# Tables of f32 rows, split into three bf16 parts after the gather

## What was changed

The tables hold f32 rows of 48 values. Both node stages store their f32 result without a split (`table3` stores straight from the sums). In the edge loops VectorE makes the parts after the gather, for four tiles at once: the upper half-word of each f32 value, read in place with a stride of two, is the first part; the remainder `rest` is f32 minus that; its upper half-word is the second part; `low`, the remainder of `rest`, is written as bf16. TensorE waits for this split of the whole group, no longer for the gather of each tile, and its moving operands of the first two parts are the half-word views.

```diff
-        tab2 = dram("tab2", (P * T, PARTS * H), BF16)
-        tab3 = dram("tab3", (P * T, PARTS * H), BF16)
+        tab2 = dram("tab2", (P * T, H))
+        tab3 = dram("tab3", (P * T, H))
...
+        gatf = A1[:, 0:U * H].rearrange("p (k c) -> p k c", k=U)
+        rest = A1[:, 3500:3500 + U * H].rearrange("p (k c) -> p k c", k=U)
+        low = A1[:, 3900:3900 + U * H // 2].bitcast(BF16).rearrange("p (k c) -> p k c", k=U)
+        gath_, resth = (v.rearrange("p k c -> p (k c)").bitcast(BF16)[:, 1::2].rearrange("p (k c) -> p k c", k=U) for v in (gatf, rest))
+        split = (gath_, resth, low)
...
             def out2(it):
                 sp.wait_ge(s_n2, it * 1 + 1)
-                sp.dma_start(tab3v[:, bass.ds(it * U, U), :], stg[0][:, 0:U].rearrange("p j b c -> p j (b c)")).then_inc(s_t3, 16)
+                sp.dma_start(tab3v[:, bass.ds(it * U, U), :], acc[:, bass.ds(it * U, U), :]).then_inc(s_t3, 16)
...
-                all_gathers((tab2, tab3)[layer - 1], lambda k: gatb[:, k].rearrange("p b c -> p (b c)"), layer, free2)
+                all_gathers((tab2, tab3)[layer - 1], lambda k: gatf[:, k, :], layer, free2)
...
     # ScalarE, nodes1
-                for s in range(2):
-                    act.wait_ge(s_pa, c + s + 1)
-                    if is_reg(q) or q > 0:
-                        act.wait_ge(s_t2[s], q * 16)
-                    act.copy(stg[s][:, :, 0, :], v3(rows_[s])).then_inc(s_pb, 1)
-                for s in range(2):
-                    act.wait_ge(s_pc, c + s + 1)
-                    act.copy(stg[s][:, :, 1, :], v3(rows_[s])).then_inc(s_pd, 1)
     # ScalarE, nodes2
-                    act.copy(stg[0][:, 0:U, 0, :], acc[:, js, :]).then_inc(s_pb, 1)
...
-                    act.copy(stg[0][:, 0:U, 1, :], v3(pbuf, U)).then_inc(s_pd, 1)
...
     # TensorE, group2
                     wait(pe, s_cm[layer], n - 1)
+                    pe.wait_ge(s_sp[layer - 1], n * 1 + 1)
                     for k in range(Q):
                         pe.wait_ge(s_oh[layer], it * U + g * Q + k + 1)
-                        pe.wait_ge(s_ga[g * Q + k], it * 16 + 16 + 16 * IT * layer)
...
                                 mm = pe.matmul(psum[:, 2 * g + k // 2, at:at + H], oneh[:, g * Q + k, tile[w]],
-                                               gatb[:, g * Q + k, b, :], start=b == 0, stop=b == PARTS - 1)
+                                               split[b][:, g * Q + k, :], start=b == 0, stop=b == PARTS - 1)
...
     # VectorE, edges
+                def parts(it, g):
+                    n = it * 2 + g
+                    if layer == 0:
+                        return
+                    for k in range(Q):
+                        dve.wait_ge(s_ga[g * Q + k], it * 16 + 16 + 16 * IT * layer)
+                    if is_reg(it) or it > 0:
+                        dve.wait_ge(s_mm[layer], n * 1 - 1)
+                    tick(it)
+                    ts = slice(g * Q, g * Q + Q)
+                    link(V.tensor_tensor(rest[:, ts, :], gatf[:, ts, :], gath_[:, ts, :], ALU.subtract))
+                    V.tensor_tensor(low[:, ts, :], rest[:, ts, :], resth[:, ts, :], ALU.subtract).then_inc(s_sp[layer - 1], 1)
...
                 def body(it, w, after):
                     own.renew()
                     produce(it, 1, w)
+                    parts(it, 1)
                     js = bases(it * U, U)
                     combine(it, 0, w, js[0:Q])
                     if after is not None:
                         produce(it + 1, 0, after)
+                        parts(it + 1, 0)
                     combine(it, 1, w, js[Q:U])
                     own.renew()
                 produce(0, 0, SEGS[0][2])
+                parts(0, 0)
...
     # VectorE, chain1
-                V.tensor_tensor(v3(y), X[:, js, :], bc(sm[5]), ALU.mult).then_inc(s_pa, 1)
-                yield
-                dve.wait_ge(s_pb, c + 1)
-                V.tensor_tensor(v3(y), v3(y), stg[s][:, :, 0, :], ALU.subtract).then_inc(s_pc, 1)
-                yield
-                dve.wait_ge(s_pd, c + 1)
-                V.tensor_tensor(stg[s][:, :, 2, :], v3(y), stg[s][:, :, 1, :], ALU.subtract).then_inc(s_n1, 1)
+                wait(dve, s_t2[s], q * 16)
+                tick(q)
+                V.tensor_tensor(stg[s], X[:, js, :], bc(sm[5]), ALU.mult).then_inc(s_n1, 1)
...
     # VectorE, table3
-                dve.sem_inc(s_pa)
-                dve.wait_ge(s_pb, j + NC + 1)
-                tick(j)
-                V.tensor_tensor(v3(pbuf, U), acc[:, js, :], stg[0][:, 0:U, 0, :], ALU.subtract).then_inc(s_pc, 1)
-                yield
-                dve.wait_ge(s_pd, j + NC + 1)
-                V.tensor_tensor(stg[0][:, 0:U, 2, :], v3(pbuf, U), stg[0][:, 0:U, 1, :], ALU.subtract).then_inc(s_n2, 1)
+                dve.sem_inc(s_n2)
```

More of the change, by code:

```diff
@@ L314, in build @@
         gat = cut(U * K1).rearrange("p (k c) -> p k c", k=U)
-        gatb = gat.rearrange("p k c -> p (k c)")[:, 0:U * PARTS * H // 2].bitcast(BF16).rearrange(
-            "p (k b c) -> p k b c", k=U, b=PARTS)
+        gatf = A1[:, 0:U * H].rearrange("p (k c) -> p k c", k=U)
[3 more added lines that the diff above has]
+        split = (gath_, resth, low)
         oneh = sb("oneh", [P, U, W * P], BF16)
@@ L357, in build @@
         ybuf, sbuf_, tbuf, ubuf = (A1[:, NCOL * a:NCOL * (a + 1)] for a in range(4))
-        stg = [A1[:, 2800 + 1008 * s:3808 + 1008 * s].bitcast(BF16).rearrange("p (j b c) -> p j b c", b=PARTS, c=H)
-               for s in range(2)]
+        stg = [A1[:, 2800 + 1008 * s:2800 + 1008 * s + NCOL].rearrange("p (j c) -> p j c", c=H) for s in range(2)]
         small = [A1[:, 4900 + 16 * a:4900 + 16 * a + CH] for a in range(8)]
@@ L441, in build @@
         s_agg, s_deg, s_dst = sem("s_agg"), sem("s_deg"), sem("s_dst")
-        s_pa, s_pb, s_pc, s_pd = (sem(n) for n in ("s_pa", "s_pb", "s_pc", "s_pd"))
+        s_sp = [sem(f"s_sp{a}") for a in (2, 3)]
         s_na2, s_ntp2, s_ncp2, s_nmm2, s_nrd, s_nrd2, s_nx = (sem(n) for n in (
@@ L635, in store_a @@
                 sp.wait_ge(s_n1, c * 1 + 1)
-                sp.dma_start(tab2v[:, bass.ds(c * CH, CH), :], stg[s].rearrange("p j b c -> p j (b c)")).then_inc(s_t2[s], 16)
+                sp.dma_start(tab2v[:, bass.ds(c * CH, CH), :], stg[s]).then_inc(s_t2[s], 16)
             load_a(0, 0)
@@ L744, in body @@
                         tick(i)
-                        to = gat[:, 0, 0:K0] if r == 0 else gatb[:, 0].rearrange("p b c -> p (b c)")
+                        to = gat[:, 0, 0:K0] if r == 0 else gatf[:, 0, :]
                         pool.indirect_dma_start(to, None, table[:, :],
@@ L1061, in nodes2 @@
                     act.copy(hT[0:2 * H, :], psum[0:2 * H, 0, :]).then_inc(s_ncp, 1)
-                if in2(i - 2):
-                    act.wait_ge(s_pc, i + NC - 1)
-                    act.copy(stg[0][:, 0:U, 1, :], v3(pbuf, U)).then_inc(s_pd, 1)
                 if in2(i - 1):
@@ L1611, in residual @@
                     mine = Tally(r_dv)
-                    sizes = [(23, 8), (14, 1), (14, 1)]
+                    sizes = [(23, 8), (13, 1), (13, 1)]
                     per, perm = sizes[r]
@@ L1659, in body @@
                                 tick(i)
-                            link(V.tensor_tensor(rw[:, 0:H], gatb[:, 0, 0, :], gatb[:, 0, 1, :], ALU.add))
-                            link(V.tensor_tensor(rw[:, 0:H], rw[:, 0:H], gatb[:, 0, 2, :], ALU.add))
+                            link(V.tensor_copy(rw[:, 0:H], gatf[:, 0, :]))
                         dve.sem_inc(r_w)
```

## The program it belongs to

```python
def _L2_gnn_ref(features, src, dst, W, b):          # third layer
    ci = jax.lax.rsqrt(jnp.maximum(out_deg, 1.0))
    cj = jax.lax.rsqrt(jnp.maximum(in_deg, 1.0))
    msg = features[src] * ci[src][:, None]
    agg = jax.ops.segment_sum(msg, dst, num_segments=n) * cj[:, None]
    h = jnp.where(in_deg[:, None] > 0, agg, features)
    return jax.nn.relu(h @ W.T + b)

def _L3_gnn_ref(x, edge_index, W, b, gamma, beta):  # fourth layer
    h = x @ W
    msg = h[src] * norm[:, None]
    agg = jax.ops.segment_sum(msg, dst, num_segments=N) + b
    ...                                             # batch norm, relu

x = _layernorm(x + _L2_gnn_ref(x, src, dst, L2_gnn_W, L2_gnn_b), axis=-1)
x = _layernorm(x + _L3_gnn_ref(x, edge_index, L3_gnn_W, L3_gnn_b, L3_gnn_gamma, L3_gnn_beta), axis=-1)
```

## The kernel as it stood

| what | value |
|---|---|
| time, median of 3 runs | 3984.14 us (3984.11 to 3984.57) |
| profiled execution, own time | 3984.87 us |
| its span | 3983.1 us |
| busy: VectorE (DVE) | 2520.0 us, 63% |
| busy: TensorE matmul (PE) / weight load (PEld) | 2121.1 us, 53% / 1739.5 us, 44% |
| busy: GpSimd (POOL) | 1853.8 us, 47% |
| busy: ScalarE (ACT) | 671.2 us, 17% |
| gathers, L714, 1176 of them | 1136.5 us, 966 ns each |

### Profiler output for the unedited kernel

One profiled execution on the slowest core, in us unless ns is written; L12 is line 12 of the kernel. 1 busy time (PEld: TensorE's weight loads), 2 busy tenths in 40 slices (PEclk: granted clock), 3 DMA queues, 4 the chain that ended last, 5 costly groups with the idle time before them and its releaser, 6 DMA issues.

```text
span 3983.1 us, 65447 instructions
## 1 busy us (share of the span) xinstructions
PE 2121.1 (53%) x16733; PEld 1739.5 (44%) x16734; DVE 2520.0 (63%) x6636; ACT 671.2 (17%) x1414; POOL 1853.8 (47%) x1973
## 2 busy tenths in 40 slices
PE   3657999900177767773434134455666633445610
PEld 2446999900065555662222123344555522334310
DVE  6454555478776666773999834455777733445688
ACT  1300000055421121211222100000334400000021
POOL 0257776500088888884000177776000067777100
PEclk9755555555565676776666555555555555555865
DMA  3734443311287888983433111111000011111023
GB/s 108 249 109 117 117 122 96 91 50 52 91 144 129 147 152 157 164 154 69 154 135 140 67 29 29 28 30 24 30 36 36 36 34 29 29 29 29 6 41 55
DMA packets 549955, 332.79 MB, mean 84 GB/s; under 512 B 431336, under 2 KB 484375, under 8 KB 549880
## 3 DMA queue, kind: packets, MB, share of 16 engines
q1 hardware_dynamic: 455240, 276.22, 24.8%
q0 software_dynamic: 94080, 55.29, 11.1%
q10 hardware_dynamic: 560, 0.40, 0.0%
HBM read 195.40 MB, written 136.35 MB: 83 GB/s over the span
## 4 chain that ended last, share of the span: by engine, by line
DVE 17%; issue 16%; DMA 10%; ACT 4%; POOL 3%; PE 1%; POOLq 1%; DVEq 1%; ACTq 0%; SPq 0%
DMA A<-tab,idx 10%; POOL A L714 3%; DVE A L1794 2%; DVE A L1791 2%; DVE A L1785 1%; DVE A L1802 1%; DVE X L1802 1%; POOL idx L704 1%; PE psum L1367 1%; DVE A L2068 1%; ACT A L949 1%; DVE A L2051 1%; ACT A L1057 1%; ACT A L1064 1%; ACT X L1073 1%
## 5 line engine op out<-in xcount | busy, mean ns | idle before, releaser
L714 POOL DMA_INDIRECT A<-tab,idx x1176 | 1136.5, 966 | 397.3 <-issue 286.4
L1745 DVE TENSOR_TENSOR ACC<-ACC,psum 128x98 f32 (+5 forms) x1176 | 358.6, 305 | 695.5 <-PE psum L1319 377.3
L805 POOL DMA_INDIRECT agg<-ACC x392 | 614.0, 1566 | 157.3 <-issue 128.0
L1319 PE MATMUL psum<-A,oneh 128*128 128x48 bf16 x6960 | 430.7, 214 | 307.4 <-DMA A<-tab,idx 269.7
L1202 PE MATMUL psum<-A 128*128 128x49 f32 x2320 | 521.6, 414 | 70.4 <-DVE A L1731 45.5
L1202 PEld LDWEIGHTS psum<-A 128*128 128x128 f32 x2320 | 505.1, 331 | 86.9 <-DVE A L1731 58.7
L1319 PEld LDWEIGHTS psum<-A,oneh 128*128 128x128 bf16 x6960 | 343.8, 114 | 350.6 <-issue 203.1
L704 POOL COPY idx<-gsrc 128x4 int32 (+1 forms) x294 | 60.1, 204 | 853.1 <-DMA tab<-A 429.6
L1316 PE MATMUL psum<-oneb,oneh 128*128 128x1 bf16 x1160 | 179.4, 175 | 318.7 <-DMA A<-tab,idx 224.2
L1300 PE MATMUL psum<-ACC,ident 128*128 128x350 f32 x448 | 166.6, 540 | 246.3 <-DMA ACC<-agg 244.7
L1316 PEld LDWEIGHTS psum<-oneb,oneh 128*128 128x128 bf16 x1160 | 132.7, 114 | 361.9 <-issue 183.3
(11 more groups left out here) (287 smaller groups left out, 3664.5 us busy)
## 6 DMA issues: line engine op xcount, KB each, us to landing
agg<-A SPq DMA_DIRECT2D x196, 200.0 KB
ACC<-agg SPq DMA_DIRECT2D x112, 350.0 KB, 5.3
A<-srcrow SPq DMA_DIRECT2D x49, 512.0 KB
A<-tab,idx POOLq DMA_INDIRECT x1176, 2.5
tab<-ACC SPq DMA_DIRECT2D x49, 324.0 KB, 2.2
tabh<-oneh SPq DMA_DIRECT2D x28, 504.0 KB, 2.9
tab<-A SPq DMA_DIRECT2D x28, 504.0 KB, 2.9
tab<-A SPq DMA_DIRECT2D x49, 288.0 KB, 2.1
```

The source lines that it names most:

```text
L714: pool.indirect_dma_start(to(g * Q + k), None, table[:, :], bass.IndirectOffsetOnAxis(ap=idx[:, g, k:k + 1], axis=0)).then_inc(s_ga[g * Q ...
L805: pool.indirect_dma_start(aggs[k][:, :], bass.IndirectOffsetOnAxis(ap=tgt[o][:, k:k + 1], axis=0), osum[o][:, k, 0:C1], None, compute_op=A ...
L1319: mm = pe.matmul(psum[:, 2 * g + k // 2, at:at + H], oneh[:, g * Q + k, tile[w]], gatb[:, g * Q + k, b, :], start=b == 0, stop=b == PARTS - 1)
L1745: link(V.tensor_tensor(a, a, ps, ALU.add))
```

## Measured

New time over old: 0.9755, so faster.

The changed kernel takes 3886.65 us, median of 4 runs (3882.02 to 3889.13), against 3984.12 us before (4 runs). The ratio is 0.9755, with a 95% interval of 0.9738 to 0.9772: 97 us less. The forecast was 3870 us, within 3838 to 3908.

A forecast was written before the change was run, and what follows sets the result against it. VectorE was taken to pace the second layer's node stage, its instructions and cast waits the third layer's turns, and GpSimd both edge loops. 3984 - 45 - 87 + 18 = 3870 us, range 3838 to 3908.

The forecast's parts named there:

- predicted 45 us off: Node stage writing the third layer's table, paced by VectorE: two subtractions go per pair, 14 x 3.25, about 45 us.
- predicted 87 us off: Layer three's node stage, 49 turns: a turn falls from 8.30 to 6.45 us, 1.85 x 47, about 87 us off.
- predicted 18 us more: Both edge loops: four-window loops lose some tenths in 60 groups; with 2.5 us at each loop's end, 18 us added.
- 9.8 to 10.4 us from first gather to last matmul: Edge loops, one group: 3.8 + 2.5 + 0.9 + 2.3 to 2.9 + 0.3 us, against a buffer wanted after 10.2 us.
- a loss of some tenths: Edge loops with four windows: some tenths of a us lost in 60 groups.
- nothing of the stretches with two and three windows: Edge loops of two and three windows: they stay as before.
- The way to the other side: Edge loops: slow half-word operands or late release cost 1.2 us in each of 196 groups, 4087 us; slower 0.04.
- Smaller rows: Edge loops: smaller rows don't change GpSimd's pace of four 0.95 us gathers with 0.30 us of issue, 5.1 us a group.

The follow-up runs named there:

- the two other traces with the same loops: Changed kernel with third layer's node-stage subtractions put back without casts, 3930.33 us; changed kernel with the two casts put back on ScalarE without subtractions, 3879.26 us.

## Review

### Why the kernel became faster by 97 us

**The main cause.** The splits into three parts left the two node stages, where VectorE, working in order, sets the pace. With the split left out of the edge loops as well, the kernel takes 0.967 of the time before, and its two edge loops have their old lengths: so the node stages are worth 131 us. In the changed kernel they are 47.9 and 83.0 us shorter, and the edge loops, which now make the split, give back 22.6 and 12.4 us.

**Second layer's node stage: predicted 45 us off, measured 47.9.** Its 14 pairs of chunks lost two subtractions of 1.63 us each. 3.42 us a pair were saved. In the trace before, 3.22 us pass from the first of the two subtractions to the next pair of chunks, and the multiplication ahead of them stands 1.74 us before the first subtraction, where after the change the next pair follows it by 1.53 us: 0.21 us more. Before, then after:

```profile
2108.88 1.62 DVE L2009 TENSOR_TENSOR A<-X,A 128x672 f32<-128x672 f32 x2
...
2110.62 1.63 DVE L2012 TENSOR_TENSOR A<-A 128x672 f32<-128x672 f32 x2
...
2113.84 0.17 DVE L1980 TENSOR_SCALAR A<-psum 128x14 f32<-128x14 f32 x1
```

```profile
2100.47 1.62 DVE L2011 TENSOR_TENSOR A<-X,A 128x672 f32<-128x672 f32 x2
...
2102.00 0.16 DVE L1980 TENSOR_SCALAR A<-psum 128x14 f32<-128x14 f32 x1
```

No run put the split back in this stage alone, so its share rests on the two traces.

**Third layer's node stage: predicted 87 us off, measured 83.0.** The forecast took 6.45 us a turn, from the turns in which the pipeline still fills and no table step runs (5.91 us) and the multiplication that stays. The turn takes 6.58 us, from 8.30. Of the 1.72 us, 0.94 us are VectorE's two subtractions: with them alone put back a turn took 7.52 us. The two casts alone on ScalarE cost nothing, 6.59 us a turn. What is left, 0.78 us, appears only where both stand together: VectorE waits for a cast, and all behind it in its queue waits too. The kernel before shows this waiting at its two subtractions, L2068 and L2071, each here with the instruction ahead of it:

```profile
3002.30 0.55 DVE L1785 TENSOR_REDUCE A<-A 128x8 f32<-128x384 f32 x1
3003.40 0.56 DVE L2068 TENSOR_TENSOR A<-ACC,A 128x384 f32<-128x384 bf16 x1 [0.55 <-ACT A L1057]
...
3004.34 0.16 DVE L1788 TENSOR_SCALAR A<-A 128x8 f32<-128x8 f32 x1
3004.53 0.56 DVE L2071 TENSOR_TENSOR A<-A 128x384 bf16<-128x384 f32 x1
```

The first subtraction starts 1.10 us behind the instruction ahead of it, the second 0.19 us; with the subtractions put back without casts these were 0.46 and 0.07 us. That is 0.64 and 0.12 us, together 0.76 of the 0.78 us. Over the stage, 78.1 us were saved from the first turn's start to the last's, less than 1.72 us in each of 48 turns since the pipeline fills in the first, and 4.8 us behind the last turn's start. The forecast's 6.45 us was 0.13 us too low.

**Edge loops: predicted 18 us more, measured 35.0; this term was half of what it should have been.** These 17 us make up nearly all of the distance between the forecast of 3870 us and the 3886.65 us measured; the forecast's range was wide enough for it. Its mechanism held. TensorE used to work on each tile when its gather landed. Now it waits until all four tiles have landed and VectorE has split them, and runs the matmuls of the group in one burst; the buffer of the group comes free later, and GpSimd, which sets the pace at 5.1 us a group, wants it after 10.2 us. Of the predicted 18 us, 5 us stood at the two loops' ends, and 5.1 us were measured there, from the last gather's issue to the end of the last combine. The other 13 us were gathers held back, and these measured 30.2 us between the first and the last gather of the two loops.

The prediction counted 9.8 to 10.4 us from first gather to last matmul, with 0.3 us of it for the hand-over, and so expected a loss of some tenths, only with four windows per tile. The trace shows 11.16 us between two uses of one buffer in the third layer's stretch with four windows. The step that failed is that count, and most of all its hand-over: from the end of the burst to GpSimd's next gather 0.97 us passed, where the count had 0.3. The last gather's issue to the split took 2.72 us, where it had 2.5; the four issues took 4.00 us instead of 3.8, partly because the first of them, having waited, took 1.07 us and not 0.95. The split (0.89 us up to the first matmul) and the burst (2.58 us) were as counted. In the fourth layer the burst is shorter, 2.14 us for its 48 matmuls, and the loss was smaller there.

What the 35 us consist of was taken apart by leaving steps out, with stage lengths that scatter by up to some 4 us from trace to trace:

- VectorE's own work is not it. With the two subtractions done on unrelated data and nobody waiting, the two loops were 3.6 us longer together than with no split, which is within the scatter.
- The burst alone is not it. With TensorE waiting for all four tiles and no split, they were 5.4 us longer, little more than the scatter. The burst began 0.94 us earlier than with the split, and the buffer was back in time.
- VectorE held at the gathers, with its work, but TensorE not waiting for it: 11.8 us longer. VectorE then reaches each combine later, and at the fourth layer's end the last two combines stand one behind the other. The loops' ends, behind the last gather, hold 5.6 of these 11.8 us.
- Split and burst in line, as in the changed kernel, give 35.8 us against no split (33.5 and 31.6 us in the two other traces with the same loops). The other 24.0 us are in the stretches with three and four windows (by starts of the combine, third layer 4.3 and 12.7 us, fourth layer 1.2 and 6.1 us; with two windows nothing). GpSimd's gathers waited for TensorE 65 times, 41.7 us in all, where before they did once for 8.9 us.

No run held VectorE at the gathers and made TensorE wait for all four tiles, but not for the split; so that it is the 0.9 us of the split in front of the burst that carries the sum over the limit is inferred from the 11.16 us against 10.2, and from the kernel with the burst alone. Nor was a third set of buffers tried, which would test the limit itself.

The prediction also expected nothing of the stretches with two and three windows. By starts of the combine, the stretches with three windows lost 4.0 us in the third layer and 1.2 in the fourth, and the fourth's with two 0.7. The third layer's stretch with two windows lost 6.5 us, and so it did with VectorE's stall alone (178.9 us against 178.6 in the changed kernel and 172.2 before). This is the start of the loop, where eight gathers have been made while VectorE still clears the sums; that VectorE can no longer use that lead as before is a reading, not shown by a run. How the 6.5 us split over the single steps there was not followed.

**The way to the other side, 1.2 us a group by slow half-word operands or held gathers,** did not come: the gathers were held by 30.2 us in 196 groups, 0.15 us a group, and the operands were not slow. The split's first subtraction, with a half-word operand, and the second, with bf16 output, take 0.36 us for 128x192 each, and with half-word operands alone twelve matmuls of TensorE took 0.65 us, as before. The Trainium skill, in "VectorE: DVE Perf Modes", section "The TRN2 errata — SBUF-src ops pay a fixed extra latency per instruction", gives the duration of an f32 tensor_tensor add as (N+151)/0.96 ns, found exact at N = 512 and 2048; for N = 192 that is an estimate of 357 ns. The trace agrees, with medians of 358 and 357 ns for the two subtractions.

**Smaller rows brought nothing to the gathers,** as forecast: the median from issue to landing is 2.5 us on both pages of the profile, for rows of 288 and of 192 bytes, and an issue still takes 0.95 us. The Trainium skill, in "DMA: Bandwidth & Descriptors", section "Anatomy of one DMA — SWDGE (gpsimd) path", puts such a DMA at about 2.0 us fixed and its bytes over 436 GB/s. By that, 24.6 kB in place of 36.9 kB would save an estimated 0.03 us; the trace agrees that the size hardly matters here, at 2.5 us and not 2.0.

### What to carry to other kernels

Moving work from a stage whose pace an engine sets to one where that engine has idle time was a gain here, but ask there not only for idle time but for the time between two uses of a buffer: add up issue, landing, new work, burst and hand-over, and compare with depth times pace. A sum that stands within a few tenths of a microsecond of that limit should be taken as over it. An engine that waits in order for another's short step pays for the wait as well: here 0.78 us a turn that neither the step nor its own work alone did cost.

### What the runs showed of the hardware

Costs did not add up: the work alone 3.6 us, the burst alone 5.4 us, VectorE's stall with its work 11.8 us, and split and burst in line 35.8 us. Below the limit of the double buffer a delay cost little; above it, it came back turn after turn: with 11.16 us against 10.2, the gathers of the third layer's 15 turns with four windows took 13.9 us longer, 0.93 us a turn. And upper half-words of f32 data, read in place as bf16 with a stride of two, served as the moving operand of all 6960 matmuls of the kernel without the split, at no measurable cost at a granted clock of 0.50 (1.2 GHz): twelve of them took 0.65 us, as with bf16 rows, and both loops were within 1 us of those with bf16 rows next to each other (519.7 and 510.8 us against 520.5 and 510.8).
